# Hi parts first, the last row's support-lo products apart, 2+3 score strips, and a store on two queues

**Profiler page.** The page is one execution under the profiler, slowest core; times in us unless marked ns, Lnnn a source line. Parts: engine busy times, 40 slices in busy tenths (PEclk is TensorE's granted clock), DMA queues, the critical chain, the costliest instruction groups (busy, mean ns, idle before and its releaser), DMA issues.

```text
span 378.9 us, 7615 instructions
## 1 busy us (share of the span) xinstructions
PE 372.3 (98%) x2885; PEld 357.3 (94%) x2885; DVE 313.2 (83%) x636; ACT 264.3 (70%) x416; POOL 83.9 (22%) x92
## 2 busy tenths in 40 slices
PE   7999999999999999999999999999999999999996
PEld 3999999999999999999988989999999999999996
DVE  5985899988998799879799779868999976766762
ACT  5875988886968697868266667656567766666771
POOL 4640000010001005000103700011211222345563
PEclk9999999999999999999999999999999999999999
DMA  7963255433344343000070056444345432312001
GB/s 237 286 181 104 80 143 166 143 111 112 112 112 111 111 111 112 0 0 2 0 248 18 2 152 203 146 147 123 108 138 150 151 93 78 80 51 55 16 17 42
DMA packets 21710, 40.26 MB, mean 106 GB/s; under 512 B 2072, under 2 KB 9008, under 8 KB 21680
## 3 DMA queue, kind: packets, MB, share of 16 engines
q1 hardware_dynamic: 12936, 22.82, 19.5%
q0 software_dynamic: 8448, 16.78, 15.3%
q10 hardware_dynamic: 296, 0.27, 0.2%
HBM read 37.76 MB, written 2.10 MB: 105 GB/s over the span
## 4 chain that ended last, share of the span: by engine, by line
PE 92%; DMA 3%; DVE 2%; issue 1%; ACT 1%; SPq 0%
PE ps L320 16%; PE ps L1368 8%; PE ps L1354 8%; PE ps L1353 8%; PE ps L1370 8%; PE ps L1369 8%; PE ps L1483 8%; PE ps L1485 8%; PE ps L1484 8%; PE ps L1467 3%; PE ps L1277 2%; PE ps L1288 2%; PE ps L1285 2%; DMA mask_t<-in_adj_t_dram 1%; DMA x_sb<-in_x_dram 1%
## 5 line engine op out<-in xcount | busy, mean ns | idle before, releaser
L1483 PE MATMUL ps<-s_hi,pt_hi 128*128 128x258 f32 x256 | 75.2, 294 | 0.1
L1368 PE MATMUL ps<-ab_hi,e_hi 128*128 128x258 f32 x256 | 72.4, 283 | 0.0
L1485 PE MATMUL ps<-s_hi,pt_lo 128*128 128x258 f32 x256 | 72.2, 282 | 0.0
L1369 PE MATMUL ps<-ab_lo,e_hi 128*128 128x256 f32 x256 | 72.1, 282 | 0.0
L1370 PE MATMUL ps<-ab_hi,e_lo 128*128 128x258 f32 x256 | 72.1, 281 | 0.0
L1484 PE MATMUL ps<-s_lo,pt_hi 128*128 128x256 f32 x256 | 71.9, 281 | 0.0
L469 POOL TENSOR_TENSOR pt_lo<-kept,pt_hi 128x512 fp32r<-128x512 f32 (+3 forms) x36 | 43.6, 1238 | 114.0 <-ACT pt_hi L708 114.0
L1353 PE MATMUL ps<-ab_hi,adj_ring 128*128 128x258 f32 x256 | 61.9, 282 | 0.0
L1354 PE MATMUL ps<-ab_lo,adj_ring 128*128 128x258 f32 x256 | 61.8, 282 | 0.0
L1484 PEld LDWEIGHTS ps<-s_lo,pt_hi 128*128 128x128 f32 x256 | 48.6, 190 | 0.0
L1370 PEld LDWEIGHTS ps<-ab_hi,e_lo 128*128 128x128 f32 x256 | 48.6, 190 | 0.0
(11 more groups left out here) (161 smaller groups left out, 821.6 us busy)
## 6 DMA issues: line engine op xcount, KB each, us to landing
adj_ring<-in_adj_t_dram POOLq DMA_DIRECT2D x16, 1024.0 KB, 5.6
mask<-in_adj_dram SPq DMA_DIRECT2D x10, 512.0 KB, 4.0
mask_t<-in_adj_t_dram SPq DMA_DIRECT2D x8, 512.0 KB, 3.8
out_dram<-o_sb SPq DMA_DIRECT2D x16, 128.0 KB, 1.7
x_sb<-in_x_dram SPq DMA_DIRECT2D x2, 512.0 KB, 6.6
mask_t<-in_adj_t_dram SPq DMA_DIRECT2D x2, 448.0 KB, 6.1
mask<-in_adj_dram SPq DMA_DIRECT2D x2, 448.0 KB, 6.0
sl_bc<-sl_dram SPq DMA_DIRECT2D x1, 768.0 KB, 4.1
```

Source lines behind the costliest of these rows:

```text
L1368: nc.tensor.matmul(ps[:, t, 0:DX], hi, ab_hi[:, j, 0, 0:DX], start=(j == 0), stop=False)
L1369: nc.tensor.matmul(ps[:, t, 0:D], hi, ab_lo[:, j, 0, 0:D], start=False, stop=False)
L1483: nc.tensor.matmul(o[:, 0:DX], pt_hi[:, j, :], s_hi[:, j, :], start=(j == 0), stop=False)
L1485: last = nc.tensor.matmul(o[:, 0:DX], pt_lo[:, j, :], s_hi[:, j, :], start=False, stop=(j == NT - 1))
```

**Starting point.**

| what | value |
|---|---|
| time, median of 3 runs | 381.08 us (380.06 to 381.47) |
| the profiled execution's own time | 380.6 us |
| its span in the trace | 378.9 us |
| TensorE matmuls, busy | 372.3 us, 98% of the span |
| VectorE, busy | 313.2 us, 83% |
| ScalarE, busy | 264.3 us, 70% |
| GpSimd, busy | 83.9 us, 22% |
| chain of waits, share of TensorE | 92% |
| ScalarE's write of stage_hi, third group of the h1 stage | 200.76 to 201.79 us |
| span cut in 40 slices, VectorE from 265 to 303 us | 90% or more in each |
| store of one row block (128 KB), issue to landing | 1.7 us, median |
| loads of 128 KB of x, issue to landing | 2.9 us, median |

**Computes.**

```python
h = jnp.maximum(_layernorm(x, axis=-1), 0.0)
x = x + _L1_gnn_ref(h, adj, weight, bias, node_w, edge_w)

def _L1_gnn_ref(x, adj, weight, bias, node_w, edge_w):
    node_att = jax.nn.softmax(x @ node_w, axis=0)
    h = x @ edge_w                       # "h1" in the kernel
    e = h @ h.T                          # the scores, symmetric
    e = jnp.where(adj > 0, e, NEG_BIG)
    edge_att = jax.nn.softmax(e, axis=1)
    combined_att = node_att * edge_att
    support = x @ weight
    output = adj * combined_att @ support
    return output + bias
```

**Change tried.** Four parts. The h1 products take the stage's hi part with both weight parts first and wait for the stage's lo part only ahead of the last two products of a tile. The strip of row block 3 (first half) and of row block 11 (second half) is shifted by one block in PSUM, so that its five blocks lie 2+3 in the two banks instead of 1+4. The last row block keeps its products of pt_hi with support-lo in a PSUM bank of their own, the last eight of them behind all others, and adds them in a second pass over the output. The last row block is stored as two halves of 64 partitions, one from the SyncE queue and one from the ScalarE queue.

```diff
@@ -37,6 +37,7 @@
     GCN_AFTER = [2, 4, 6, 7]
     HALF = NT // 2
     NAT = 3
+    LO_BANK = 2
     SLOPE = 0.01
     NEG_BIG = 9.0e15
     F32_MAX = 3.0e38
@@ -207,6 +208,8 @@
         quarter_done, o_ready = sem("quarter_done"), sem("o_ready")
         rr_ready, rf_ready, rc_ready = sem("rr_ready"), sem("rf_ready"), sem("rc_ready")
         out_stored = [sem("out_stored0"), sem("out_stored1")]
+        last_sum_done, last_lo_done, last_main = sem("last_sum_done"), sem("last_lo_done"), sem("last_main")
+        last_stored = sem("last_stored")
 
         sl_dram = nc.dram_tensor("sl_dram", [(NT - GT) * P], f32).ap()
         xg = x.rearrange("(g t p) d -> g p t d", t=GT, p=P)
@@ -305,6 +308,13 @@
 
         def own_quarter_count(i, q):
             return sum(len(own_quarters(n)) for n in range(i)) + q - i // 4 + 1
+
+        def strip_at(i, h):
+
+            return 1 if (i, h) in ((HALF // 2 - 1, 0), (HALF + HALF // 2 - 1, 1)) else 0
+
+        def strip_columns(i, h, k0, k1):
+            return slice((k0 - strip_at(i, h)) * P, (k1 - strip_at(i, h)) * P)
 
         def row_bank(i):
             return 0 if i < HALF else i % 2
@@ -392,9 +402,10 @@
                     sp.wait_ge(o_ready, i)
                     sp.dma_start(out_v[i - 1], o_sb[:, (i - 1) % 2, :]).then_inc(out_stored[(i - 1) % 2], 16)
             sp.wait_ge(o_ready, NT)
-            sp.dma_start(out_v[NT - 1], o_sb[:, (NT - 1) % 2, :]).then_inc(out_stored[(NT - 1) % 2], 16)
-            for s in range(2):
-                sp.wait_ge(out_stored[s], 16 * (NT // 2))
+            sp.dma_start(out_v[NT - 1][0:P // 2], o_sb[0:P // 2, (NT - 1) % 2, :]).then_inc(last_stored, 16)
+            sp.wait_ge(out_stored[0], 16 * (NT // 2))
+            sp.wait_ge(out_stored[1], 16 * (NT // 2 - 1))
+            sp.wait_ge(last_stored, 32)
 
 
         @block.gpsimd
@@ -741,6 +752,8 @@
                     kept_exp(n, q)
                     if q > 0:
                         kept_hi(n, q - 1)
+            act.wait_ge(o_ready, NT)
+            act.dma_start(out_v[NT - 1][P // 2:P], o_sb[P // 2:P, (NT - 1) % 2, :]).then_inc(last_stored, 16)
 
 
         @block.vector
@@ -1048,7 +1061,7 @@
                     dve.wait_ge(em_ready, m)
                 nc.vector.memset(wait_cell[:, :], 0.0)
                 nc.vector.tensor_tensor_reduce(
-                    out=em[:, i % 2, k0 * P:k1 * P], in0=strips[:, k0 * P:k1 * P],
+                    out=em[:, i % 2, k0 * P:k1 * P], in0=strips[:, strip_columns(i, h, k0, k1)],
                     in1=mask[:, m % NAT, 0:k1 - k0, :].rearrange("p t n -> p (t n)"),
                     scale=1.0, scalar=-3.0e38, op0=ALU.add, op1=ALU.max,
                     accum_out=row_max3[:, i % 2, h:h + 1]).then_inc(em_ready, 1)
@@ -1061,12 +1074,14 @@
                     w = (mask_t0, mask_t1)[strip_slot(i, h)]
                     if h == 1:
                         last = nc.vector.tensor_tensor(
-                            kept[:, k0 - HALF:, i, :], strips[:, k0 * P:k1 * P].rearrange("p (t n) -> p t n", n=P),
+                            kept[:, k0 - HALF:, i, :],
+                            strips[:, strip_columns(i, h, k0, k1)].rearrange("p (t n) -> p t n", n=P),
                             w[:, 0:k1 - k0, :], ALU.add)
                     else:
                         for k in range(k0, k1):
                             last = nc.vector.tensor_tensor(kept_column(k, i, i + 1).squeeze(1),
-                                                           strips[:, k * P:(k + 1) * P], w[:, k - k0, :], ALU.add)
+                                                           strips[:, strip_columns(i, h, k, k + 1)],
+                                                           w[:, k - k0, :], ALU.add)
                     last.then_inc(kept_ready, 1)
 
             def first_maxima(i):
@@ -1139,6 +1154,27 @@
                     dve.wait_ge(out_stored[s], 16 * (i // 2))
                 nc.vector.scalar_tensor_tensor(out=o_sb[:, s, :], in0=ps[:, 6 + s, 0:D],
                                                scalar=row_coef[:, s:s + 1], in1=x_sb[:, i, :],
+                                               op0=ALU.mult, op1=ALU.add).then_inc(o_ready, 1)
+
+            def finish_last_row():
+
+                i, s = NT - 1, (NT - 1) % 2
+                dve.wait_ge(last_sum_done, 1)
+                nc.vector.reciprocal(row_rsum[:, s:s + 1], ps[:, 6 + s, D:D + 1]).then_inc(rr_ready, 1)
+                dve.wait_ge(rr_ready, i + 1)
+                dve.wait_ge(rf_ready, i + 1)
+                nc.vector.tensor_tensor(row_coef[:, s:s + 1], row_rsum[:, s:s + 1], row_flag[:, i:i + 1], ALU.mult
+                                        ).then_inc(rc_ready, 1)
+                dve.wait_ge(rc_ready, i + 1)
+                dve.wait_ge(xbias_ready, 2 + i // GT)
+                dve.wait_ge(out_stored[s], 16 * (i // 2))
+                nc.vector.scalar_tensor_tensor(out=o_sb[:, s, :], in0=ps[:, 6 + s, 0:D],
+                                               scalar=row_coef[:, s:s + 1], in1=x_sb[:, i, :],
+                                               op0=ALU.mult, op1=ALU.add).then_inc(last_main, 1)
+                dve.wait_ge(last_lo_done, 1)
+                dve.wait_ge(last_main, 1)
+                nc.vector.scalar_tensor_tensor(out=o_sb[:, s, :], in0=ps[:, LO_BANK, 0:D],
+                                               scalar=row_coef[:, s:s + 1], in1=o_sb[:, s, :],
                                                op0=ALU.mult, op1=ALU.add).then_inc(o_ready, 1)
 
             def node_attention():
@@ -1192,7 +1228,7 @@
                 column_maxima(n)
                 if i >= HALF:
                     finish_row(i - 1)
-            finish_row(NT - 1)
+            finish_last_row()
 
 
         @block.tensor
@@ -1396,14 +1432,19 @@
             for g in range(NG):
                 n = NG + g
                 pe.wait_ge(sthi_ready, stage_turn(n))
-                pe.wait_ge(stlo_ready, stage_turn(n))
-                every = slice(0, GN)
                 for m in range(KD):
                     if g >= 1:
                         pe.wait_ge(h1_lo, (g - 1) * KD + m + 1)
                     rows = slice(m * P, (m + 1) * P)
-                    three_products(ps[:, 6 + m, :], lambda k: w1_hi[:, k, rows], lambda k: w1_lo[:, k, rows],
-                                   stage(stage_hi, n, every), stage(stage_lo, n, every)).then_inc(h1_done, 1)
+                    for a, w in enumerate((w1_hi, w1_lo)):
+                        for k in range(KD):
+                            nc.tensor.matmul(ps[:, 6 + m, :], w[:, k, rows], stage_hi[:, n % 2, k, :],
+                                             start=(a == 0 and k == 0), stop=False)
+                    pe.wait_ge(stlo_ready, stage_turn(n))
+                    for k in range(KD):
+                        last = nc.tensor.matmul(ps[:, 6 + m, :], w1_hi[:, k, rows], stage_lo[:, n % 2, k, :],
+                                                start=False, stop=(k == KD - 1))
+                    last.then_inc(h1_done, 1)
                 if g < NG - 1:
                     transpose_group(n + 1)
                 for t in range(GT):
@@ -1425,14 +1466,15 @@
                     pe.wait_ge(kept_ready, kept_count(i - 1, h))
                 if h == 0 and 0 < i < 4:
                     column_maximum(i)
-                rows = slice(i * P, (i + 1) * P)
+                rows, at = slice(i * P, (i + 1) * P), strip_at(i, h)
+                k0, k1 = own_span(i, h)
                 for c in range(2 * h, 2 * h + 2):
-                    j0 = max(4 * c, i)
-                    if j0 < 4 * c + 4:
-                        cols = slice(j0 * P, (c + 1) * GN)
-                        last = three_products(ps[:, c, (j0 - 4 * c) * P:GN], lambda k: hh_hi[:, k, rows],
-                                              lambda k: hh_lo[:, k, rows], lambda k: hh_hi[:, k, cols],
-                                              lambda k: hh_lo[:, k, cols])
+                    j0, j1 = max(4 * c + at, k0), min(4 * c + 4 + at, k1)
+                    if j0 < j1:
+                        cols = slice(j0 * P, j1 * P)
+                        last = three_products(ps[:, c, (j0 - at - 4 * c) * P:(j1 - at - 4 * c) * P],
+                                              lambda k: hh_hi[:, k, rows], lambda k: hh_lo[:, k, rows],
+                                              lambda k: hh_hi[:, k, cols], lambda k: hh_lo[:, k, cols])
                 last.then_inc(e_done, 1)
 
             def column_maximum(i):
@@ -1485,6 +1527,27 @@
                     last = nc.tensor.matmul(o[:, 0:DX], pt_lo[:, j, :], s_hi[:, j, :], start=False,
                                             stop=(j == NT - 1))
                 last.then_inc(quarter_done, 1)
+
+            def last_row_products():
+
+                i = NT - 1
+                pe.wait_ge(o_ready, i - 1)
+                o, low = ps[:, 6 + i % 2, :], ps[:, LO_BANK, 0:D]
+                for q in range(4):
```

(19 more changed lines are left out.)

**Forecast.** TensorE, busy 98% of the span, was taken to bound the kernel wherever the change acts. The terms 0.47 + 0.52 + 0.40 + 0.1 = 1.5 us took 381.1 to 379.6 us, range 378.7 to 380.8.

**Effect.** About level: a run takes 0.25% less time than it did.

| | before | changed |
|---|---|---|
| time, median of 15 runs | 380.62 us (379.67 to 381.47) | 379.71 us (378.70 to 380.57) |
| ratio to before, 95% interval | | 0.9975 [0.9966, 0.9984] |
| the profiled execution's own time | 380.6 us | 380.01 us |
| its span in the trace | 378.9 us | 378.3 us |

The change makes the kernel 0.25% faster, about 0.95 us, where 1.5 us were forecast. The page of the changed kernel begins with these lines; TensorE is as full as before.

What follows compares the result with a forecast made beforehand.

Steps and rivals of the forecast that it cites:

- within 0.5%: Outcome class for the whole kernel's time against before: chance 0.62, beside 0.31 for faster by over 0.5% and 0.07 for slower.
- Halving it on two queues gives perhaps 0.1 us.: Last store, 376.72 to 378.9 us, mostly latency: halving it on two queues was to gain perhaps 0.1 us.
- The way to slower, 381.8 us.: ScalarE's queue lands its half after 2.9 us against 1.7, and VectorE takes back the first two gains; slower: 0.07.
- The h1 stage, 0.47 us.: Four hi products fill TensorE's idle wait for VectorE's stage_lo before the first h1 product at 204.08: worth 0.47 us.
- The strips, 0.26 us each.: Rows 3 and 11, blocks split 2+3 instead of 1+4: 1.79 us instead of 2.05, 0.26 less each, 0.52 for both.
- The end of the last row, 0.40 us.: Last eight support-lo products cover reciprocal, coefficient and output; only one more pass of 0.48 us follows: worth 0.40 us.
- VectorE, nearly full from 265 to 303 us, takes gains back.: Part of the slower case: VectorE, nearly full in that stretch, takes back the first two gains (0.47 and 0.52 us).

**Why the prediction was right in direction and too large.**

The prediction said 1.5 us, 0.4% faster, with "within 0.5%" as the likeliest outcome; the measured ratio is 0.9975, some 0.95 us. The main cause of the difference is the split store: the other three parts of the change gave 1.6 us to the end, and storing the last row block in two halves took about 0.6 us back. With the store alone put back the kernel took 378.37 us against 380.14 (ratio 0.995 [0.9933, 0.9967]); with the split store alone on the kernel before it took 380.92 against 380.14 (1.0017 [1.0006, 1.0029]). That the measured 379.71 us lies only 0.1 from the 379.6 that was forecast is luck: the forecast started from 381.1, the median of three runs, where fifteen runs gave 380.62, and a start 0.5 us too high hid a gain 0.6 us too large.

- *"Halving it on two queues gives perhaps 0.1 us."* This step failed. The end came 2.19 us after VectorE's last pass before and 2.77 after the change, 0.58 more (these ends are read from the traces' nanoseconds). The profile before had only the store of a whole block, 0.33 us to issue and 1.7 to land, and the prediction took a half to be no slower than that. Stored alone, a half of 64 partitions took 0.55 us to issue and 2.0 to land, and the end came 2.50 us after the last pass, against 2.18 for a whole block in the changed kernel: 0.32 us for the half itself. The second half beside it landed after 2.3 us, and brought the remaining 0.27. A whole block on ScalarE's queue ended 0.09 us later than on SyncE's, so the queue's idleness, the way to slower that the prediction named, is not the main part. The Trainium skill says in "DMA: Bandwidth & Descriptors", section "Issuing engines are not separate DMA queues", that starting transfers on several engines at once saves only the time that a sequencer needs to start them. The traces agree: both halves behind one another on SyncE's queue ended 3.15 us after the last pass, on two queues 2.77, 0.38 us sooner, and starting a half took 0.55. Against one whole block, which took 0.33 to start, nothing was left of that.
- *The way to slower, 381.8 us.* It took the half on ScalarE's queue to land like "the 128 KB loads there", after 2.9 us. Those loads of x run on SyncE's queue; on ScalarE's the kernel before has one load of 256 KB, which landed after 3.0 us, and three small ones. The half landed after 2.3. The price was also 0.1 us low by its own terms: 381.1 - 0.40 + (2.9 - 1.7) = 381.9.
- *The h1 stage, 0.47 us.* The wait for stage_lo ahead of the third group was taken away as forecast; the term was too small. The stage took 26.19 us before and 25.52 after; with the old order put back it took 26.20 again. The gain is 0.67 us. The 0.47 us of idling that the timeline showed was counted from the end of the last product before the gap; from the start of that pair of products to the start of the next it was 204.08 - 203.21 = 0.87 us, where undisturbed pairs of that kind follow at 0.24. The difference, 0.63, is nearly the whole gain. That the other groups show no such wait was not quite so: in the second group VectorE finished stage_lo at 195.50 + 1.21 = 196.71 us, and the first h1 product followed at 196.81 with no idle time shown, but the next pair of products came 197.35 - 196.81 = 0.54 us later instead of 0.46 to 0.47.
- *The strips, 0.26 us each.* Row block 3 went from 2.05 to 1.76 us and row block 11 from 2.05 to 1.78: 0.29 and 0.27, 0.56 for both against 0.52. Six products of 128 columns cost 0.67 us, nearly as much as the 0.71 to 0.73 of six with 256, while 384 instead of 512 columns save 1.38 - 1.06 = 0.32. The Trainium skill, "TensorE: Matmul & The Clock Gate", section "Back-to-back issue gap", has it that the spacing in a stream of weight loads and products is set by both operations. These rows fit that, as a product of half the columns came only 6 to 8 per cent sooner; that it was the weight load was not tried.
- *The end of the last row, 0.40 us.* From the first of the last row's 48 products to the end of VectorE's last pass it took 376.72 - 369.82 = 6.90 us before and 375.54 - 369.01 = 6.53 after: 0.37.
- *VectorE, nearly full from 265 to 303 us, takes gains back.* It did not: from the second half of row block 0's products to the end of VectorE's last pass it took 143.98 us before and 143.06 after, 0.92 less, and the strips and the last row, each measured by itself, make 0.56 + 0.37 = 0.93.

Summed from the traces: 0.67 + 0.56 + 0.37 - 0.58 = 1.0 us, against the 0.95 us of the measured ratio. The changed kernel's own trace shows only 0.6 us, since its load of mask_t took 5.97 us instead of 5.65 and held the second half of row block 0's products. That was scatter: in the three traces with the h1 order of before the load took 5.58 to 5.88 us, in the five with the new order 4.99 to 5.97.

What in the half makes it slow, its 64 partitions or its 64 KB, stays open: no half by columns over all 128 partitions was tried. The traces show where the time goes: the first packet of a whole block starts 0.83 us after the issue and its last one ends after 1.35; for the half alone it is 1.20 and 1.66. The data are under way for 0.46 us against 0.52; the half loses its time before they start, 0.37 us, of which the longer issue is 0.22. Nor was it tried what makes the second half land 0.3 us after the first: a half alone on ScalarE's queue was not run.

**What to carry to other kernels.**

A last store that is mostly latency was not made shorter here by cutting it in two: read the issue and the landing of a transfer of the very shape that is to be used, and don't scale those of a larger one. A wait of a pipelined engine is better read from the distance from start to start around it less the usual distance, which here was 0.16 us more than the idle time shown (0.63 against 0.47), and close to the 0.67 us that were gained. For changes of a few tenths of a microsecond, cut each trace at fixed events and compare the pieces; the eight traces here reach the first h1 product between 189.99 and 191.28 us, and nothing ahead of it was changed.

**What the runs showed of the hardware.**

- A store of 64 partitions of 1 KB (64 KB) took 0.55 us to issue on SyncE's queue (0.59 for the second of two there) and 0.57 to 0.58 on ScalarE's, and one of 128 partitions (128 KB) only 0.33 to 0.34 and 0.38, in every trace that has one. At the end of the kernel the smaller one, alone, landed 2.0 us after its issue, the larger one after 1.7.
- The data of the half alone began to move 1.20 us after its issue, those of a whole block on SyncE's queue 0.83 us after, in every trace that has one as its last store.
- The products just behind a wait came late too: in the third group of the kernel before, the first two pairs of h1 products start 204.61 - 204.08 = 0.53 us apart, in the changed kernel without the wait 203.94 - 203.48 = 0.46.
